# Ones through TensorE at the start, and the square root ahead of ScalarE's scaling, in a routed feed-forward kernel

**Trace summary.** One profiled execution on the slowest core, in us unless ns is written; L12 is line 12 of the kernel. 1 busy time (PEld: TensorE's weight loads), 2 busy tenths in 40 slices (PEclk: granted clock), 3 DMA queues, 4 the chain that ended last, 5 costly groups with the idle time before them and its releaser, 6 DMA issues.

```text
span 974.2 us, 19276 instructions
## 1 busy us (share of the span) xinstructions
PE 932.7 (96%) x6402; PEld 891.0 (91%) x6403; DVE 470.1 (48%) x1068; ACT 539.6 (55%) x1231; POOL 390.7 (40%) x419
## 2 busy tenths in 40 slices
PE   6999939999999999999999999999999999999994
PEld 3666629999999999999999999999999999999994
DVE  3488765435543354344533454445334544343341
ACT  6877606555655565556555565565555655555551
POOL 0000012545445355454553544545535445455333
PEclk9999959999999999999999999999999999999998
DMA  9566543622443225222532234225322322223222
GB/s 324 178 220 218 176 131 138 135 37 52 69 107 48 39 50 132 41 50 44 134 45 38 49 53 121 49 44 135 45 38 49 49 38 49 44 50 45 37 33 33
DMA packets 53402, 82.04 MB, mean 84 GB/s; under 512 B 6592, under 2 KB 42432, under 8 KB 52992
## 3 DMA queue, kind: packets, MB, share of 16 engines
q0 software_dynamic: 26496, 36.76, 23.3%
q1 hardware_dynamic: 25328, 44.42, 13.6%
q10 hardware_dynamic: 1552, 0.53, 0.2%
HBM read 54.16 MB, written 35.93 MB: 92 GB/s over the span
## 4 chain that ended last, share of the span: by engine, by line
PE 84%; issue 14%; POOL 1%; DMA 0%; DVE 0%; POOLq 0%; DVEq 0%
PE bank L511 14%; PE bank L512 14%; PE bank L513 13%; PE bank L499 13%; PE bank L500 13%; PE bank L501 13%; PE bank L489 3%; POOL out_rows L350 0%; DMA sb_xg<-hidden,sb_gather_ids 0%; POOL sb_xg L337 0%; DVE sb_y L997 0%; DVE sb_y L1003 0%; POOL sb_add_ids L347 0%; POOL sb_gather_ids L332 0%; POOL sb_ids_ring L333 0%
## 5 line engine op out<-in xcount | busy, mean ns | idle before, releaser
L670 ACT ACTIVATE sb_h_raw<-bank,sb_b_now 128x384 f32<-128x384 f32 x368 | 215.0, 584 | 280.6 <-PE bank L501 280.5
L971 DVE TENSOR_TENSOR sb_h_lo<-sb_h_raw,sb_h_hi 128x384 fp32r<-128x384 f32 x368 | 205.3, 558 | 319.6 <-ACT sb_h_hi L670 319.4
L511 PE MATMUL bank<-sb_w_hi,sb_h_hi 128*128 128x256 f32 x1104 | 314.8, 285 | 0.0
L512 PE MATMUL bank<-sb_w_lo,sb_h_hi 128*128 128x256 f32 x1104 | 311.3, 282 | 0.0
L513 PE MATMUL bank<-sb_w_hi,sb_h_lo 128*128 128x256 f32 x1104 | 309.7, 281 | 0.0
L499 PE MATMUL bank<-sb_xt_hi,sb_w_hi 128*128 128x384 f32 x736 | 250.0, 340 | 1.7 <-issue 1.7
L500 PE MATMUL bank<-sb_xt_lo,sb_w_hi 128*128 128x384 f32 x736 | 249.9, 339 | 0.0
L501 PE MATMUL bank<-sb_xt_hi,sb_w_lo 128*128 128x384 f32 x736 | 249.6, 339 | 0.0
L350 POOL DMA_INDIRECT out_rows<-sb_y,sb_add_ids x138 | 221.5, 1605 | 67.8 <-POOL sb_add_ids L347 37.9
L670 ACT ACTIVATE sb_h_hi<-bank,sb_b_now 128x384 fp32r<-128x384 f32 x368 | 212.7, 578 | 0.0
L513 PEld LDWEIGHTS bank<-sb_w_hi,sb_h_lo 128*128 128x128 f32 x1104 | 208.3, 189 | 0.0
(11 more groups left out here) (112 smaller groups left out, 583.0 us busy)
## 6 DMA issues: line engine op xcount, KB each, us to landing
sb_w_raw<-in_w SPq DMA_DIRECT2D x16, 1024.0 KB, 7.9
hidden<-sb_rows SPq DMA_DIRECT2D x4, 2112.0 KB, 9.2
sb_x<-in_x_t SPq DMA_DIRECT2D x16, 512.0 KB, 4.4
out_rows<-in_x SPq DMA_DIRECT2D x16, 512.0 KB, 5.6
sb_xg<-hidden,sb_gather_ids POOLq DMA_INDIRECT x138
out_rows<-sb_y,sb_add_ids POOLq DMA_INDIRECT x138, 3.8
sb_b<-in_b SPq DMA_DIRECT2D x1, 1024.0 KB, 4.9
hidden<-sb_empty SPq DMA_DIRECT2D x3, 132.0 KB, 8.2
```

What stands on the lines that cost most here:

```text
L511: pe.matmul(y, hi, w_hi[u][:, cols], start=(f == 0), stop=False)
L512: pe.matmul(y, hi, w_lo[u][:, cols], start=False, stop=False)
L670: ins = act.activation(h, h_bank[f % H_BANKS][:, 0:SLOTS], ACT.Gelu_apprx_tanh, bias=b1_now[u][:, f:f + 1])
L971: dve.tensor_tensor(h_lo[f % RING][:, :], h_raw[f % RING], h_hi[f % RING][:, :].bitcast(F32), ALU.subtract).then_inc(h_ready, 1)
```

**Old kernel.**

| what | value |
|---|---|
| median of 3 runs | 974.43 us (974.03 to 974.87) |
| the profiled execution's own time | 976.05 us |
| its span in the profile | 974.2 us |
| TensorE matmuls busy | 932.7 us (96%) |
| ScalarE busy | 539.6 us (55%) |
| VectorE busy | 470.1 us (48%) |

**Computes.**

```python
ys = y * scale                       # y: 128 x 256, scale = 1/16
d = rsqrt(einsum('bi,io->bo', ys * ys, weight * weight) + EPS)
hidden = einsum('bsi,io->bso', x * ys[:, None, :], weight) * d[:, None, :]
...
logits = hidden @ wr.T               # 8 experts, two per token
# each expert takes at most 2560 tokens: gelu(xg @ w1 + b1) @ w2 + b2,
# scaled by the gate and added into its tokens
out = x + ffn
```

**Change tried.** TensorE waits for the tile of ones and multiplies it by itself 44 times into bank 6, which nobody reads before it is written anew. VectorE scales both halves of group 0's x; ScalarE no longer scales group 0, takes the square root first and then scales group 1. VectorE scales the upper half of group 1 after it has added EPS. The waits of TensorE for the lower halves are renumbered.

```diff
--- before.py
+++ after.py
@@ -63,6 +63,7 @@
 PIECES = 2 * WCOLS // PIECE
 PAD = SUBS * P
 NO_SLOT = float(1 << 16)
+WARM = 44
 BIG = 3.0e38
 assert COLS * P < NO_SLOT and MID <= 1 << 11 and SETS % 2 == 0
 
@@ -184,6 +185,8 @@
         set_pe = sem("set_pe")
         set_act = sem("set_act")
         zeros = sem("zeros")
+        ones_set = sem("ones_set")
+        xs_first = sem("xs_first")
         w_loaded = sem("w_loaded")
 
         x_loaded = [sem(f"x_loaded{i}") for i in range(X_RING)]
@@ -392,6 +395,10 @@
 
         @block.tensor
         def _(pe):
+
+            pe.wait_ge(ones_set, 1)
+            for _ in range(WARM):
+                pe.matmul(bank[6][:, 0:P], ones_sb[:, :], ones_sb[:, :], start=True, stop=True)
             pe.wait_ge(set_dve, 4)
             for o in range(KC):
                 for k in range(KC):
@@ -401,7 +408,10 @@
 
             def modulate(g):
 
-                pe.wait_ge(xs_lower, g + 1)
+                if g == 0:
+                    pe.wait_ge(xs_first, 1)
+                else:
+                    pe.wait_ge(xs_lower, g)
                 pe.wait_ge(xs_upper, g + 1)
                 for o in range(KC):
                     c = KC * g + o
@@ -602,11 +612,9 @@
                     ins = act.mul(cols, cols, ys_t[:, 0, b:b + 1])
                 ins.then_inc(xs_lower, 1)
 
-            act.wait_ge(set_dve, 2)
-            scale_x(0)
-            scale_x(1)
             act.wait_ge(set_dve, 5)
             act.activation(root_t[:, :], var_t[:, :], ACT.Sqrt).then_inc(set_act, 1)
+            scale_x(1)
 
             def split_piece(u, i, n_loaded):
                 if i == 0:
@@ -714,7 +722,7 @@
 
             dve.memset(empty_sb[:, 0:1], 0.0).then_inc(zeros, 1)
             dve.memset(empty_sb[:, 1:], 0.0).then_inc(set_dve, 1)
-            dve.memset(ones_sb[:, :], 1.0)
+            dve.memset(ones_sb[:, :], 1.0).then_inc(ones_set, 1)
             dve.memset(before[:, :], 0.0)
             scale = 1.0 / float(np.sqrt(np.float32(D)))
             ys_flat = ys_t[:, :, :].rearrange("p k b -> p (k b)")
@@ -735,9 +743,11 @@
                 dve.tensor_tensor(cols, cols, by_batch(ys_t, 1, g), ALU.mult).then_inc(xs_upper, 1)
 
             scale_x(0)
-            scale_x(1)
+            cols0 = x_in[0][:, 0, :].rearrange("p (b s) -> p b s", s=S)
+            dve.tensor_tensor(cols0, cols0, by_batch(ys_t, 0, 0), ALU.mult).then_inc(xs_first, 1)
             dve.wait_ge(set_pe, 1)
             dve.tensor_scalar(var_t[:, :], bank[7][:, 0:KC * B], EPS, None, ALU.add).then_inc(set_dve, 1)
+            scale_x(1)
             dve.wait_ge(set_act, 1)
             dve.reciprocal(root_t[:, :], root_t[:, :]).then_inc(set_dve, 1)
             dve.wait_ge(set_dve, 6)
```

**Outcome.** Run time stayed within half a per cent, down by 0.21%.

| | before | after |
|---|---|---|
| median of 11 executions | 974.53 us (974.03 to 975.99) | 972.63 us |
| ratio | | 0.9979, 95% interval 0.9969 to 0.9988 |
| profiled execution's own time | 976.05 us | 973.61 us |
| its span | 974.2 us | 971.8 us |

Two later sets of runs of the same changed kernel gave 0.9975 (0.9965 to 0.9986) and 0.9978 (0.9968 to 0.9988). The executions of the changed kernel lie in two places: eight of the first set took 972.04 to 972.80 us, two more 973.61 and 974.09. The eleventh took 1862.85 us, a slow execution that the ratio leaves out; it has no trace, its cause is not known, and none of the 17 later executions of this kernel was longer than 974.13.

A forecast was written before the change was run, and what follows sets the result against it. The prediction took TensorE in the first 17 us to be bound by the chain making the first factors d. Gains of 2.25 us there and 0.4 from later half-clock stretches gave 974.4 - 2.65 = 971.8 us, range 970.2 to 973.4.

The forecast's parts named there:

- the 0.2% of the forecast: Whole kernel: faster by over 0.2% given chance 0.62, within 0.2% 0.36, slower 0.02.
- the risen clock: At the start: TensorE's clock is up after the 44 products, so variance products take about 1.05 us, ending near 8.25.
- The chain of d: First 17 us: root behind 16 scalings; reciprocal starts near 9.25 instead of 11.50, so d and the stall's end come 2.25 earlier.
- With the clock up, the variance products take about 1.05: Variance products at the start: about 1.05 us at the raised clock instead of 2.08, ending near 8.25.
- sized too long: The 44 products at the start: some 0.09 us each at full rate, at most twice that at first, ending about 7.15.
- the overrun that was feared: At the start: the products at half rate overrun 7.15, when the squared weights arrive, by about 2 us; no separate chance.
- 0.4 us from the later half-rate stretches: At 43 us and before the experts: half-clock stretches fall differently on shifted work, gaining 0.4 us, uncertain by a microsecond.
- its other side: At the start: twelve records keep most of their 7.08 us, hiding the root's gain; about 974.0 or 975.0 us, no separate chance.

**Why the prediction was right in its time, and which steps failed.**

**The main cause.** The factors d, by which the modulation's output is scaled, come earlier, and with them the first PSUM bank that TensorE waits for. The thirteenth record of TensorE's modulation products is the first that needs such a bank, so its start shows the gain. Two parts add up. The root no longer stands behind ScalarE's scaling of the first two groups of x: with the new order alone and no products of ones this record moved from 16.71 to 15.60 us and the kernel took 973.63 us in place of 974.60. And with the products ahead of it, TensorE's clock has risen by the time of the variance products (squared ys by squared weight) in part of the executions: these then take 1.16 us in place of 2.08. In the one such execution of the changed kernel that has a trace, of 972.34 us, the thirteenth record starts at 14.55. The 16.71 - 14.55 = 2.16 us at the start come out as a span shorter by 2.1 us than in the second trace of the kernel before, 970.5 against 972.6.

**The time was right in part by luck.** The forecast of 971.8 us lies 0.8 below the measured 972.63, and the gain of 0.21%, by its interval 0.12 to 0.31%, does not say on which side of the 0.2% of the forecast it lies. The sum took the risen clock as certain. In the three sets of the changed kernel the executions of 971.89 to 972.80 us were eight of ten, five of eight and four of eight; with fewer of them the median is longer, 973.11 in the last set.

**The chain of d was read rightly.** The prediction said that the root waits behind sixteen scalings although its input is complete, that it would start near 8.75 and the reciprocal near 9.25, and that TensorE's wait for the bank would end 2.25 us earlier. In the trace of the 972.34 us execution the root starts at 8.78, the reciprocal at 9.26, and the wait ends 2.16 earlier. Handing the lower half of the first group to VectorE costs it 0.69 us, where ScalarE takes about 2.0 us for its eight instructions. The Trainium skill, "Trainium Architecture — The Big Picture", section "The five engines, in one table", calls ScalarE wrong for simple arithmetic, with VectorE up to about three times faster per element; the trace agrees, with 2.00 against 0.68 us for 128 x 512 elements, though the 2.00 are eight instructions and the 0.68 one, so this is not a rate per element alone.

**The step that failed: "With the clock up, the variance products take about 1.05".** The sum took this for given. Three of four traces of the changed kernel show it not so: 44 products ran for 4.87 to 4.88 us at half rate, and the variance products behind them took 2.07 to 2.08 us. The clock rose later, between 10.6 and 10.9 us, as the weight loads of the modulation show, 0.85 us apart until then and 0.43 behind. In the fourth trace of the changed kernel it rose while the products ran; in the three traces without the products it rose only between 11.1 and 12.8 us. Where the products ran at half rate throughout, the start gained 1.1 us and the executions took 973.35 to 973.61 us. The products were also sized too long, at up to 0.18 us each at half rate, where they took 0.11. So the overrun that was feared did not occur: they ended at about 6.3 at the latest, 0.9 us ahead of the squared weights. The Trainium skill, "TensorE: Matmul & The Clock Gate", section on the "warmup" mystery, says that the number of slow products differs from run to run of the same kernel; the traces agree, with 4.87 and 4.20 us for the same 44 products.

**A term with no cause: 0.4 us from the later half-rate stretches.** The stretch at 43 us was taken from one trace as part of the kernel. A second trace of the same kernel before does not have it (granted clock 1.00 from 40 to 50 us where the first has 0.83), and the new order alone had it again (0.83), so it is no fixed part of either kernel. Whether the change makes it rarer is not shown. The other stretch, ahead of the experts, stayed: from 130 to 140 us the granted clock is 0.50 in both traces before and in all four after. The term is half of the 0.8 us by which the median stands above the predicted 971.8: without it the sum gives 974.53 - 2.25 = 972.3. The eight shorter executions of the first set alone have a median of 972.4, and the three longer ones lift it to 972.63.

**Would TensorE's slow start hide the root's gain?** The prediction held this as its other side. It did not happen in these traces: with the order alone the thirteenth record came at 15.60 as soon as d allowed, after its weight load had waited 0.47 us, and in the second trace before the first twelve records took 6.33 us in place of 7.08 while the thirteenth came only 0.09 earlier. TensorE has slack there in the traced executions.

**The products alone are no gain.** In the old order the clock rose, the variance products took 1.16 us, and the root still waited for ScalarE until 11.10; the kernel took 976.32 us, longer than the 974.60 of the kernel before. The products pay here only once the root follows the variance directly.

**What stays open.** With 64 products the kernel took 974.10 us and with 52 it took 975.10, though both traces show the start with the gain (14.78 and 14.56). Of this, 1.36 and 0.94 us are seen: TensorE idles in the first expert because ScalarE waits for the second expert's weights, which landed at 152.7 and 152.2 us in place of the 151.0 of the 972.34 us execution. With 64 products the load was issued at the same time as there (140.25 and 140.29 us) and took longer to land; why, and the rest of the 975.10, was not found. There is no trace of an execution of the changed kernel near 974.1, none of the one of 1862.85 us, and none that explains why the products without the new order took 1.7 us more than the kernel before.

**What to carry to other kernels.**

Look for an instruction that stands in an engine's program behind work that is needed later, and move the one on the long chain ahead, if need be by giving the work to the engine with room; that was worth 1.0 us alone, and 1.1 us at the start in the traces in which the clock rose late. Products that nobody reads can bring the clock up earlier, but only in some executions, and they pay only if the work behind them is what the end waits for; more of them gave less here. Take a half-rate stretch as a property of a kernel only after a second trace has it too.

**What had not been expected.**

An idle TensorE can lose the clock again within the start: in the old order with products it stood for 1.25 and 0.86 us around variance products that ran at the full rate, the granted clock fell to 0.50 (the lower level, 1.2 GHz) by 10 us, and the first twelve modulation records took 6.97 us in place of the 5.39 of a full-rate start. And a gain at the start can be taken back 140 us later: ScalarE waits there for the second expert's weights, 3.25 and 3.35 us in the two traces before and 3.82 in the 972.34 us execution, and where these landed later, with 52 and 64 products, TensorE waited as well. Whether a still earlier start would gain more is not shown.
